# Mean and variance by one aggregation instruction per tile of tokens, in a kernel with new slots and unrolled loops

**Trace summary.** One profiled execution on the slowest core, in us unless ns is written; L12 is line 12 of the kernel. 1 busy time (PEld: TensorE's weight loads), 2 busy tenths in 40 slices (PEclk: granted clock), 3 DMA queues, 4 the chain that ended last, 5 costly groups with the idle time before them and its releaser, 6 DMA issues.

```text
span 959.5 us, 17480 instructions
## 1 busy us (share of the span) xinstructions
PE 819.3 (85%) x5259; PEld 376.0 (39%) x5260; DVE 642.9 (67%) x1580; ACT 507.3 (53%) x1026; POOL 297.3 (31%) x317
## 2 busy tenths in 40 slices
PE   5887878897899889979997999789977889868996
PEld 2443332233324333343333333333332232338996
DVE  2432987579768977896779677966895587133443
ACT  2114048536763676367636763675365757515663
POOL 2523322503350335033503350335032011033564
PEclk9999999999999999999999999999999999997999
DMA  4205003200430042004200520051005102274441
GB/s 116 81 15 156 25 12 118 68 17 19 140 89 24 12 151 77 22 11 160 68 22 11 168 59 22 11 174 54 22 1 185 37 24 65 56 229 113 127 131 50
DMA packets 64908, 70.61 MB, mean 74 GB/s; under 512 B 8627, under 2 KB 56392, under 8 KB 64864
## 3 DMA queue, kind: packets, MB, share of 16 engines
q1 hardware_dynamic: 60960, 60.85, 21.7%
q0 software_dynamic: 3328, 8.41, 2.4%
q10 hardware_dynamic: 576, 0.79, 0.3%
HBM read 35.96 MB, written 23.84 MB: 62 GB/s over the span
## 4 chain that ended last, share of the span: by engine, by line
PE 36%; issue 25%; DVE 14%; POOL 13%; ACT 8%; DMA 1%; POOLq 1%; SPq 1%; ACTq 0%; DVEq 0%
PE bank L1217 8%; PE bank L1171 6%; PE bank L1201 5%; DVE negmax L1553 5%; PE bank L982 5%; POOL out L774 4%; ACT exps L898 3%; PE bank L1003 3%; POOL rstd L646 2%; PE bank L1034 2%; DVE stats L1355 2%; DVE scores_m L1380 2%; ACT norm L798 2%; PE bank L966 2%; POOL q_blocks L663 1%
## 5 line engine op out<-in xcount | busy, mean ns | idle before, releaser
L898 ACT ACTIVATE exps<-bank 128x512 f32<-128x512 f32 x512 | 292.5, 596 | 241.4 <-PE bank L1201 239.2
L1553 DVE TENSOR_REDUCE negmax<-bank 128x1 f32<-128x512 f32 x512 | 333.6, 683 | 91.1 <-PE bank L1171 90.3
L1171 PE MATMUL bank<-k_packed,q_pairs 128*128 128x512 bf16 x512 | 199.7, 394 | 46.5 <-DVE negmax L1553 44.5
L1201 PE MATMUL bank<-q_pairs,k_packed 128*128 128x512 bf16 x512 | 198.5, 392 | 25.9 <-ACT exps L898 19.3
L646 POOL TENSOR_TENSOR rstd<-vareps,minus_half 128x4 f32<-128x4 f32 x40 | 40.8, 1019 | 432.5 <-DVE vareps L1369 432.5
L1217 PE MATMUL bank<-exps,vones 128*32 128x512 f32 x1024 | 139.9, 618 | 5.3 <-ACT yT L903 5.3
L1171 PEld LDWEIGHTS bank<-k_packed,q_pairs 128*128 128x128 bf16 x512 | 49.3, 97 | 225.1 <-DVE negmax L1553 156.4
L1201 PEld LDWEIGHTS bank<-q_pairs,k_packed 128*128 128x128 bf16 x512 | 50.3, 100 | 129.2 <-ACT exps L898 85.6
L1380 DVE TENSOR_TENSOR scores_m<-bank,table 128x1024 f32<-128x1024 f32 x64 | 78.1, 1224 | 27.9 <-PE bank L982 27.3
L982 PE MATMUL bank<-q_blocks,kT 64*128 64x512 f32 x256 | 71.7, 639 | 6.5 <-DVE scores_m L1380 5.8
L663 POOL TENSOR_TENSOR q_blocks<-qT,table 128x1024 f32<-128x1024 f32 x32 | 59.7, 1896 | 19.9 <-ACT qT L825 19.9
(11 more groups left out here) (167 smaller groups left out, 1061.4 us busy)
## 6 DMA issues: line engine op xcount, KB each, us to landing
k_packed<-packed_rows SPq DMA_DIRECT2D x32, 256.0 KB, 2.8
q_pairs<-packed_rows SPq DMA_DIRECT2D x128, 64.0 KB, 2.5
q_blocks<-slots SPq DMA_DIRECT2D x40, 192.5 KB, 2.4
packed_rows<-parts SPq DMA_DIRECT2D x24, 256.0 KB
packed_rows<-parts SPq DMA_DIRECT2D x8, 384.0 KB
packed_rows<-parts SPq DMA_DIRECT2D x24, 128.0 KB
x<-in_x SPq DMA_DIRECT2D x8, 256.0 KB, 2.9
rows<-modulation SPq DMA_DIRECT2D x8, 256.0 KB, 7.9
```

The source lines that it names most:

```text
L898: nc.scalar.activation(exps[:, w % EXP_RING, j, :], bank[:, 2 + m % 2, :], ACT.Exp, scale=SCALE).then_inc(exp_ready, 1)
L1171: mm(bank[:, a % 2, :], tile(q_pairs[:, g, j], t), k_part(g, j), start=True, stop=True)\
L1201: mm(bank[:, 2 + m % 2, :], tile(k_part(g, j), t), q_pairs[:, g, j], start=True, stop=True).then_inc(s2_mm, 1)
L1553: V.tensor_reduce(negmax[:, g, j, t:t + 1], bank[:, a % 2, :], AX, ALU.max, negate=True)\
```

**Starting point.**

- time, median of 3 runs: 963.11 us (962.31 to 963.2)
- the profiled execution's own time, and its span: 961.29 us, 959.5 us
- TensorE (PE) busy: 819.3 us, 85%
- VectorE (DVE) busy: 642.9 us, 67%
- ScalarE (ACT) busy: 507.3 us, 53%
- GpSimd (POOL) busy: 297.3 us, 31%
- granted TensorE clock, mean: 0.971 of full speed

**Computes.**

```python
def _layernorm(x, axis=-1, eps=1e-05):
    m = jnp.mean(x, axis=axis, keepdims=True)
    v = jnp.var(x, axis=axis, keepdims=True)
    return (x - m) / jnp.sqrt(v + eps)

# per row of 512 tokens
h = _layernorm(x) * (1 + ca) + sa                  # LN_X
# first attention (silu, rope, causal, no softmax); its output is normalized: LN_ATTN
x = x + ga * attn(h)
h = _layernorm(x) * (1 + cb) + sb                  # LN_X1
# second block: softmax attention, 16 heads of 8, within a row; then experts chosen by argmax
x2 = h + msa(layernorm(h, ln1_w, ln1_b))           # LN_H
y = x2 + moe(layernorm(x2, ln2_w, ln2_b))          # LN2
x = x + gb * y
```

**Change tried.**

`variances` keeps its `bn_stats` per tile. The seven operations on `[128, 4]` that joined the even and odd halves of the statistics go; four `bn_aggr` take their place, one per tile of tokens, each writing a mean and a variance. GpSimd now adds epsilon and negates the mean (two small operations on `[128, 4]`, with constants set at the start). Slots of several pieces are renumbered, a period has 71 slots and not 72, and every loop of every engine is written out.

```diff
-DVE_STEPS = 71
+DVE_STEPS = 41
-PERIOD = 72
+PERIOD = 71
-P_AT, PROJ_AT, LN2_AT, T2_AT, LOGITS_AT, ROUTE_AT, COUNT_AT = 30, 33, 21, 39, 41, 42, 46
-VALUES_AT = 29
+P_AT, PROJ_AT, LN2_AT, T2_AT, LOGITS_AT, ROUTE_AT, COUNT_AT = 30, 33, 14, 39, 41, 42, 46
+VALUES_AT = 16
-LN_X1_AT, LN_H_AT, T_H_AT, KEY_AT = 29, 37, 44, (47, 48)
+LN_X1_AT, LN_H_AT, T_H_AT, KEY_AT = 26, 37, 44, (47, 48)
-LN_X_AT, T_X_AT, QKV_AT, GATE_AT, ROPE_AT, TURN_AT, T_QK_AT = 45, 51, (52, 54, 55, 56), 25, 45, 84, 66
-UNITS_AT, ATTENDS_AT = (71, 73, 75, 77, 79, 81, 82, 85), (78, 82, 83, 87)
-LN_ATTN_AT, T_ATTN_AT, OUT_AT, X1_AT = 89, 96, 98, 108
-NORM_X_AT, NORM_ATTN_AT, NORM_X1_AT, NORM_H_AT, NORM2_AT = 48, 93, 33, 42, 37
+LN_X_AT, T_X_AT, QKV_AT, GATE_AT, ROPE_AT, TURN_AT, T_QK_AT = 44, 51, (52, 54, 55, 56), 21, 36, 87, 66
+UNITS_AT, ATTENDS_AT = (71, 73, 75, 77, 79, 81, 82, 85), (78, 82, 83, 88)
+LN_ATTN_AT, T_ATTN_AT, OUT_AT, X1_AT = 90, 96, 98, 112
+NORM_X_AT, NORM_ATTN_AT, NORM_X1_AT, NORM_H_AT, NORM2_AT = 48, 93, 31, 42, 37
...
-            with sp.Fori(1, B - 2) as i:
+            for i in range(1, B - 2):
                 softmax_row(i, True, True, True)
...
-            def rsqrt(ready, done, count, k=0):
+            def rsqrt(ready, done, count, k=0, doubled=False):
                 pool.wait_ge(ready, count)
+                nc.gpsimd.tensor_tensor(vareps[:, k], moments[:, k, :, 1], epsilons[:, int(doubled), :], ALU.add)\
+                    .then_inc(root_ready, 1)
+                nc.gpsimd.tensor_tensor(offset[:, k], moments[:, k, :, 0], minus_one[:, :], ALU.mult)\
+                    .then_inc(root_ready, 1)
+                pool.wait_ge(root_ready, roots[0] + roots[1] + 1)
                 nc.gpsimd.tensor_tensor(rstd[:, k], vareps[:, k], minus_half[:, :], ALU.pow).then_inc(root_ready, 1)
-                roots[1] += 1
+                roots[1] += 3
                 pool.wait_ge(root_ready, roots[0] + roots[1])
-                nc.gpsimd.tensor_tensor(offset[:, k], moments[:, k, 0, :], rstd[:, k], ALU.mult).then_inc(done, 1)
+                nc.gpsimd.tensor_tensor(offset[:, k], offset[:, k], rstd[:, k], ALU.mult).then_inc(done, 1)
...
-            with pool.Fori(0, SLOT_TILES // RING) as k:
+            for k in range(0, SLOT_TILES // RING):
...
-            with act.Fori(1, B - 2) as i:
+            for i in range(1, B - 2):
...
-            with pe.Fori(1, B - 2) as i:
+            for i in range(1, B - 2):
...
-            def variances(at, src, eps, signal, k=0):
+            def variances(at, src, signal, k=0):
                 for t in range(NT):
                     if t == 2:
                         yield at + 1
                     step(V.bn_stats(stats[:, k, t, :], src[:, t, :]))
                 yield at + 2
                 settle()
-                (mean_e, var_e), (mean_o, var_o) = ((stats[:, k, :, n], stats[:, k, :, n + 1]) for n in (1, 4))
-                mean, diff, var = (moments[:, k, n, :] for n in range(3))
-                step(V.tensor_tensor(mean, mean_e, mean_o, ALU.add))
-                step(V.tensor_tensor(diff, mean_e, mean_o, ALU.subtract))
-                step(V.tensor_tensor(var, var_e, var_o, ALU.add))
-                settle()
-                step(V.tensor_scalar(mean, mean, -0.5, None, ALU.mult))
-                step(V.tensor_tensor(diff, diff, diff, ALU.mult))
-                step(V.tensor_scalar(var, var, 1.0 / P, eps, ALU.mult, ALU.add))
-                settle()
-                V.scalar_tensor_tensor(vareps[:, k], diff, 0.25, var, ALU.mult, ALU.add).then_inc(signal, 1)
+                for t in range(NT):
+                    last = V.bn_aggr(moments[:, k, t, :], stats[:, k, t, :])
+                last.then_inc(signal, 1)
...
-            with dve.Fori(1, B - 2) as i:
+            for i in range(1, B - 2):
                 steps[:] = [(i - 1) * DVE_STEPS + so_far, 0]
                 softmax_row(i, i + 1, finish(i - 1), branch(i + 1), outputs(i), inputs(i + 2))
...
-            with dve.Fori(1, SLOT_TILES // RING - 1) as k:
+            for k in range(1, SLOT_TILES // RING - 1):
```

More of the change, by code:

```diff
@@ L188, in build @@
         stats = sb("stats", [P, 2, NT, 6])
-        moments = sb("moments", [P, 2, 3, NT])
+        moments = sb("moments", [P, 2, NT, 2])
+        epsilons = sb("epsilons", [P, 2, NT])
+        minus_one = sb("minus_one", [P, NT])
         vareps = sb("vareps", [P, 2, NT])
@@ L615, in _ @@
                 load_z(r, r)
-            with sp.Fori(1, SLOT_TILES // RING) as k:
+            for k in range(1, SLOT_TILES // RING):
                 for r in range(RING):
@@ L625, in _ @@
             nc.gpsimd.memset(minus_half[:, :], -0.5).then_inc(zeroed, 1)
+            nc.gpsimd.memset(epsilons[:, 0, :], EPS).then_inc(zeroed, 1)
+            nc.gpsimd.memset(epsilons[:, 1, :], 4 * EPS).then_inc(zeroed, 1)
+            nc.gpsimd.memset(minus_one[:, :], -1.0).then_inc(zeroed, 1)
             nc.gpsimd.memset(v_heads[:, :, :, :].rearrange("p a b c -> p (a b c)"), 0.0).then_inc(zeroed, 1)
@@ L628, in _ @@
             nc.gpsimd.memset(vones[:, :, :, :].rearrange("p a b c -> p (a b c)"), 0.0).then_inc(zeroed, 1)
-            pool.wait_ge(zeroed, 3)
+            pool.wait_ge(zeroed, 6)
             nc.gpsimd.memset(vones[:, :, :, HD:HD + 1].rearrange("p a b c -> p (a b c)"), 1.0).then_inc(zeroed, 1)
@@ L742, in softmax_row @@
                         query_blocks(ahead, c)
-                    rsqrt(var_ready, rstd_ready, ahead * LNS + LN_ATTN + 1)
+                    rsqrt(var_ready, rstd_ready, ahead * LNS + LN_ATTN + 1, 0, True)
             rsqrt(var_ready, rstd_ready, 1)
@@ L751, in _ @@
                 query_blocks(0, c)
-            rsqrt(var_ready, rstd_ready, LN_ATTN + 1)
+            rsqrt(var_ready, rstd_ready, LN_ATTN + 1, 0, True)
             softmax_row(None, 0, 1)
@@ L755, in _ @@
             so_far = roots[1]
-            with pool.Fori(1, B - 2) as i:
-                roots[:] = [(i - 1) * (LNS + 1) + so_far, 0]
+            for i in range(1, B - 2):
+                roots[:] = [(i - 1) * 3 * (LNS + 1) + so_far, 0]
                 softmax_row(i - 1, i + 1, i + 2)
-                assert roots[1] == LNS + 1, roots
-            roots[:] = [(B - 3) * (LNS + 1) + so_far, 0]
+                assert roots[1] == 3 * (LNS + 1), roots
+            roots[:] = [(B - 3) * 3 * (LNS + 1) + so_far, 0]
             softmax_row(B - 3, B - 1, None)
@@ L807, in inputs @@
                 if is_row(row, 0):
-                    act.wait_ge(zeroed, 2)
+                    act.wait_ge(zeroed, 5)
                 yield T_X_AT + 1
@@ L934, in _ @@
             copy_z(0, 0)
-            with act.Fori(0, SLOT_TILES // RING - 1) as k:
+            for k in range(0, SLOT_TILES // RING - 1):
                 for r in range(RING):
@@ L1038, in inputs @@
                     pe.wait_ge(prepared, PREPARED)
-                    pe.wait_ge(zeroed, 4)
+                    pe.wait_ge(zeroed, 7)
                 pe.wait_ge(silu_ready, row * NT + NT - 1)
@@ L1296, in _ @@
                     down(n - 1, n - 1, n < 3)
-            with pe.Fori(1, SLOT_TILES // RING - 1) as k:
+            for k in range(1, SLOT_TILES // RING - 1):
                 for r in range(RING):
@@ L1406, in inputs @@
                     dve.wait_ge(norm_ready, row * LNS)
-                yield from variances(LN_X_AT, x, EPS, var_ready)
+                yield from variances(LN_X_AT, x, var_ready)
                 for t in range(NT):
@@ L1430, in inputs @@
                 dve.wait_ge(attn_transposed, row + 1)
-                yield from variances(LN_ATTN_AT, tiles(6), 4 * EPS, var_ready)
+                yield from variances(LN_ATTN_AT, tiles(6), var_ready)
                 yield X1_AT
@@ L1445, in branch @@
                 dve.wait_ge(x1_ready, row + 1)
-                yield from variances(LN_X1_AT, x1, EPS, var_ready)
+                yield from variances(LN_X1_AT, x1, var_ready)
                 yield LN_H_AT
                 dve.wait_ge(h_ready, row + 1)
-                yield from variances(LN_H_AT, h, EPS, var_ready)
+                yield from variances(LN_H_AT, h, var_ready)
                 for part in range(2):
@@ L1483, in finish @@
                 dve.wait_ge(x2_ready, row + 1)
-                yield from variances(LN2_AT, h_kept, EPS, var2_ready, 1)
+                yield from variances(LN2_AT, h_kept, var2_ready, 1)
                 yield NORM2_AT
```

**Predicted.** The prediction took TensorE to bound the kernel's middle, waiting in order for VectorE. It counted 20 us for standing still and about 2 us for loops, the rest nothing: 22 us less, 941 us, between 925 and 954.

**After the run.** Faster: a run takes 3.6% less time than it did.

The changed kernel takes 927.26 us (926.38 to 928.94), the kernel before, on the same chip, 962.71 us: a ratio of 0.9643, interval 0.9623 to 0.9663. That is 35 us less; the range held it, but the gain was over half as much again as the 22 us forecast.

What follows compares the result with a forecast made beforehand.

Steps and rivals of the forecast that it cites:

- direction and mechanism: Middle rows: TensorE loses 6.7 us a row waiting for VectorE, blocked behind GpSimd's additions; chance of faster 0.88.
- the reason given for which operations stand still: Mean and variance operations: the seven have two inputs from SBUF; aggregations with one input each were expected not to block.
- shorter work: VectorE's moment groups: four aggregations should cost no more than the quiet group's 0.78 us; nothing counted.
- standing still: VectorE's blocked groups behind GpSimd's additions: 3.4 us a row over about six rows, 20 us, nearly all on the path.
- slots: Moved slots of the row's pieces: could not be priced, put at nothing.
- The feared loss by later slots: Later attention normalization and residual sum delay the next row's keys: 5 us a row lost, about 973 us; slower 0.07.
- loops: Unrolled loops: a branch for each pass and register arithmetic go, about 2 us as a guess.
- GpSimd's two more operations per normalization: GpSimd in each normalization: two more small operations, set against the shorter wait ahead of them.

**Why the prediction was right, and which terms were mis-sized.**

**Right: direction and mechanism.** The forecast was that VectorE's small moment operations stand still behind GpSimd's 512-element additions, that aggregations would not, and that TensorE waits for the reductions behind them. Before, four operations of a middle row took 0.79 to 1.16 us instead of 0.15 to 0.17; after, no aggregation of 160 takes over 0.182 us, even while GpSimd adds, and TensorE's wait for reductions fell from 6.7 to 2.1 us a row. The main cause of the gain is the aggregation. With the loops written out and the new slots in both kernels, the seven operations take 952.08 us and the four aggregations 927.26 us: 24.8 of the 35 us. Eleven aggregations per normalization, seven of them read by nothing, are as long as the seven operations when these run free; with them the kernel takes 938.70 us, so 13.4 us of it come from no longer standing still and 11.4 us from shorter work (10.7 and 9.1 us in the three profiled executions, whose mean granted clocks are 0.981, 0.981 and 0.983). Middle rows at full granted clock agree: 93.03, 91.15 and 90.27 us, with 5.0, 3.0 and 2.1 us of TensorE's wait for reductions.

**Failed: the reason given for which operations stand still.** It was put down to two inputs from SBUF. But the multiplication by -0.5 has one and took 1.16 us, ending with GpSimd's addition. The Trainium skill, page "SBUF — State Buffer", section "Who interferes with whom", says that two-input operations contend with a GpSimd operation that reads SBUF, and that `tensor_scalar` can do so too, by a mode that uses two ports. The traces agree as to which operations were hit: `tensor_tensor` took up to 1.26 us, `tensor_scalar` up to 1.17, `bn_aggr` never over 0.183. In which mode the multiplication ran, they do not show.

**Mis-sized: shorter work, put at nothing.** A group of four aggregations occupies 0.28 us, where the seven operations took 0.78 us even when free. Seven more aggregations in each group cost the changed kernel 11.4 us.

**Mis-sized: standing still, put at 20 us, "nearly all of it on the path".** VectorE's own loss was counted about right: before, 24 operations in six rows took 0.66 to 1.19 us, together some 21 us more than when free. In the time of the kernel the end of it was worth 13.4 us with the new slots. That 20 us is near the 18.1 us of the aggregations on the old slots, those of the kernel before (954.66 to 936.52 us), is luck, since errors cancel there: shorter work added to the gain, and part of it turned into a new wait. TensorE's wait for reductions fell to 2.8 us a row, and a wait of 1.6 us for the normalized rows of the second normalization took its place, because GpSimd's two additions still stood ahead of the root that they need. How the 18.1 us divide was not separated: eleven aggregations on the old slots took 958.97 us, with TensorE's clock falling more often.

**Mis-sized: slots, put at nothing.** With the seven operations the new slots give nothing that can be measured in the whole kernel (ratio 0.9918, 0.989 to 0.9946, against 0.9922, 0.9897 to 0.9946, with the loops alone), though a middle row falls from 95.14 us at a granted clock of 0.96 to 93.03 us at 1.00. With the aggregations they give 9.3 us (936.52 to 927.26): the wait for the normalized rows shrinks from 1.6 to 0.2 us a row, and the granted clock holds at 1.00 in the middle rows. The feared loss by later slots did not come; rows became shorter.

**Mis-sized: loops, guessed at 2 us.** Loops written out alone took 954.66 against 961.77 us: 7.1 us. The rows gained nothing. In the expert tiles, where the profile shows 4.3 us of it, each pass of the loop on ScalarE had loaded its tables twice, 1.28 us each, eight loads where one was left after; some 3.2 of the 4.3 us lie in the steps around these loads. The Trainium skill, page "ScalarE: Activation LUTs", section "What ACT_TABLE_LOAD costs", puts the load itself at about 1283 ns and a switch with its drain at about 2.66 us. The trace agrees on the load, 1.283 us; a drain of that length does not show in it, as a load at 884.71 us starts 0.01 us behind the activation before it, and the next activation 0.02 us behind the load. What lies outside the tiles, 2.8 us, has no cause shown.

**Not priced: GpSimd's two more operations per normalization.** They were set against a shorter wait. GpSimd is busy 1.4 us more in a row (30.3 to 31.7 us); what that costs was not separated.

**Missing: TensorE's clock.** In two middle rows before, the granted clock is 0.98 and 0.96 with stretches at 0.50 (1.2 of 2.4 GHz); after, it is 1.00 in such rows. Read in steps of 2 us between 224 and 700 us, it falls below 0.97 seven times before, five times with the loops alone, five times with the aggregations on the old slots, and not once after. What a fall is worth shows in the old slots. Seven more aggregations cost 22.4 us there, with a clock that fell nine times, and six idle products of TensorE, which nothing reads, put into its wait of 1.6 us in each row, took 9.7 us off that kernel again (958.97 to 949.29 us; a late row with two falls 95.05 us, without them 92.95 us). In that row it is about 1 us a fall, so the seven falls of the kernel before are some 7 of the 35 us, an estimate from these rows; they are part of the terms above and not one more. A wait of 1.57 us in the kernel with four aggregations on the old slots did not bring the clock down at that place, so the length of one wait doesn't decide; what does was not settled.

The parts add up in the order loops, aggregations, slots: 7.1 + 18.1 + 9.3 = 34.5 us, against 35.4 us measured directly; the last term sets runs on two chips side by side, whose kernels before took 961.77 and 962.71 us.

**What to carry to other kernels.**

When a tiny VectorE operation takes 1 us in a busy stretch and 0.15 us elsewhere, look for a GpSimd operation that ends at the same moment, and for a form of the operation that does not meet it; here that was worth 13.4 us. Price an order of slots together with the durations that it was laid out for, since here the same slots were worth 9 us with the aggregations and nothing measurable with the seven operations. And when added or removed work moves the time by more than its length, compare the granted clock of the same row before giving the work the credit.

**What the runs showed of the hardware.**

- `bn_aggr` of 6 values into 2 on 128 partitions takes 0.15 us, four in a row occupy 0.28 us with GpSimd idle and 0.30 us inside a GpSimd addition of 1.27 us.
- `tensor_scalar` on 128x4 with a single SBUF input took up to 1.17 us behind a GpSimd addition, and 0.17 us when free.
- In a written loop whose body uses two functions of ScalarE, the tables were loaded twice in each pass, 1.283 us each; written out, one load was left for all 40 tiles.
- Six idle matmuls in a wait of TensorE of 1.6 us in each row made a kernel 9.7 us faster; a late row ran at a granted clock of 1.00 where it had been 0.96.
